# Attention and mixture-of-experts layer: shared expert's left-over channels as one full tile, router's products moved

**Profiler page.** One profiled execution on the slowest core, in us unless ns is written; L12 is line 12 of the kernel. 1 busy time (PEld: TensorE's weight loads), 2 busy tenths in 40 slices (PEclk: granted clock), 3 DMA queues, 4 the chain that ended last, 5 costly groups with the idle time before them and its releaser, 6 DMA issues.

```text
span 509.7 us, 13434 instructions
## 1 busy us (share of the span) xinstructions
PE 438.3 (86%) x4704; PEld 300.6 (59%) x4704; DVE 351.8 (69%) x1138; ACT 280.6 (55%) x689; POOL 207.2 (41%) x267
## 2 busy tenths in 40 slices
PE   1666989999999999999999999987547999999970
PEld 0344666776776766767767767654334666666640
DVE  4645467888888788888888887767744666666620
ACT  1255666867867867877778678652212443444430
POOL 3024343442442333334334423421017077877544
PEclk9988899999999999999999999997755999999995
DMA  6425328446335245255164583831514689954423
GB/s 195 145 85 154 121 93 258 127 137 211 106 109 184 98 140 165 89 168 161 68 192 122 166 264 122 279 100 61 169 57 135 194 236 244 281 110 83 61 33 32
DMA packets 76789, 73.31 MB, mean 144 GB/s; under 512 B 6110, under 2 KB 68424, under 8 KB 76744
## 3 DMA queue, kind: packets, MB, share of 16 engines
q1 hardware_dynamic: 70600, 64.22, 39.9%
q0 software_dynamic: 6144, 8.51, 9.3%
HBM read 47.26 MB, written 26.38 MB: 144 GB/s over the span
## 4 chain that ended last, share of the span: by engine, by line
PE 68%; DVE 12%; issue 6%; ACT 5%; DMA 4%; POOL 2%; SPq 1%; POOLq 0%; DVEq 0%; ACTq 0%
PE bank L688 7%; PE bank L428 6%; PE bank L547 6%; PE bank L460 6%; PE bank L473 6%; PE bank L429 6%; PE bank L430 5%; PE bank L663 5%; PE bank L485 3%; PE bank L563 3%; PE bank L676 3%; PE bank L445 2%; PE bank L446 2%; PE bank L464 2%; DMA q_st<-rows_d,slot_tok 2%
## 5 line engine op out<-in xcount | busy, mean ns | idle before, releaser
L870 POOL TENSOR_SCALAR_AFFINE_SELECT a_sq<-a_sq 128x512 f32<-128x512 f32 x128 | 81.2, 644 | 174.9 <-ACT a_sq L712 174.2
L712 ACT ACTIVATE a_sq<-bank 128x384 f32<-128x384 f32 x256 | 107.5, 511 | 15.1 <-PE bank L446 14.7
L688 PE MATMUL bank<-v_w,a_sq 128*128 128x256 f32 x160 | 42.1, 394 | 6.3 <-ACT v_w L814 6.3
L428 PE MATMUL bank<-x_hi,w_hi 128*128 128x256 f16 x128 | 37.4, 292 | 5.2 <-DVE x_lo L986 2.8
L460 PE MATMUL bank<-a_sq,v_w 128*32 128x256 f32 x512 | 41.3, 394 | 0.4 <-POOL a_sq L870 0.4
L429 PE MATMUL bank<-x_hi,w_lo 128*128 128x256 f16 x128 | 37.4, 292 | 0.0
L430 PE MATMUL bank<-x_lo,w_hi 128*128 128x256 f16 x128 | 37.2, 291 | 0.0
L688 PEld LDWEIGHTS bank<-v_w,a_sq 128*128 128x128 f32 x160 | 28.0, 191 | 14.8 <-issue 12.4
L925 POOL DMA_INDIRECT out_x<-v_w,idx_s x16 | 25.1, 1570 | 23.5 <-ACT v_w L824 19.5
L753 ACT CAST x_hi<-bank 128x512 f16<-128x512 f32 x16 | 9.4, 585 | 45.8 <-PE bank L473 45.8
L547 PE MATMUL bank<-wo_s,o_nt 128*128 128x256 f32 x128 | 33.0, 402 | 1.2 <-ACT o_nt L743 1.2
(11 more groups left out here) (196 smaller groups left out, 1278.7 us busy)
## 6 DMA issues: line engine op xcount, KB each, us to landing
k_stack_d<-k_hl SPq DMA_DIRECT2D x32, 256.0 KB, 2.5
q_st<-q_stack_d SPq DMA_DIRECT2D x32, 256.0 KB, 3.3
k_st<-k_stack_d SPq DMA_DIRECT2D x16, 512.0 KB, 4.5
w_gu<-in_wgu SPq DMA_DIRECT2D x16, 384.0 KB, 4.4
rows_d<-row SPq DMA_DIRECT2D x16, 320.0 KB, 3.0
x_all<-in_wgu SPq DMA_DIRECT2D x12, 384.0 KB, 4.1
x_all<-in_x SPq DMA_DIRECT2D x16, 256.0 KB, 4.6
q_stack_d<-q_hl SPq DMA_DIRECT2D x16, 256.0 KB, 2.1
```

The source lines that it names most:

```text
L428: pe.matmul(o, w[0], xx[0], start=first, stop=False)
L688: mm = pe.matmul(SUM[i], same[q % 2][j][:, 128 * i:128 * i + 128], e_o[k % 4], start=i == j and i % 2 == 0, stop=j == GROUP - 1, skip_grou ...
L712: sq = act.activation(a_sq[:, h % 8, :], S_BANK[h % 4][:, 0:384], ACT.Square)
L870: m = pool.affine_select(out=a, in_=a, pattern=[[0, 2], [0, 2], [1, P]], compare_op=ALU.is_ge, fill=0.0, base=0, channel_multiplier=-1)
```

**Starting point.**

- time, median of 3 runs: 512.12 us (511.15 to 512.17)
- profiled execution, its own time: 511.44 us
- profiled execution, span: 509.7 us
- mean granted TensorE clock: 0.939 of full speed
- TensorE matmuls busy: 438.3 us, 86%
- VectorE busy: 351.8 us, 69%
- ScalarE busy: 280.6 us, 55%
- GpSimd busy: 207.2 us, 41%

**Computes.**

```python
x = hidden + attention(layernorm(hidden))          # 16 batches x 256 tokens x 256 channels
xf = layernorm(x)
scores = softmax(xf @ gate_w.T)                    # 64 experts, top 6 are kept
...
shared = silu(xf @ shared_gate_w.T) * (xf @ shared_up_w.T) @ shared_down_w.T   # 192 channels
out = x + routed + shared
```

**Patch.** The left-over 64 channels of the shared gate projection and the 64 of the shared up projection become one full tile of 128 rows: gate in partitions 0 to 63, up in 64 to 127. Its matmuls stand with the gate projection, in that projection's bank (columns 256 to 511). A new VectorE stage, hidden_rest, multiplies the two halves of that tile across partitions; the product of the first 128 channels (hidden_shared) is 256 columns wide in place of 384. Tanh, the gated product and the two splits of the hidden tile (hs) are 512 columns wide in place of 384. The router's products (gate) take the fifth place in the order of the banks, in the bank of the gate projection, ahead of q; the up projection takes the ninth, behind k. The later stages of both move with them on ScalarE and VectorE. The weights of the three arrive in one transfer, in another order of columns, and hs is set to zero once, at the start.

```diff
@@ -78,11 +78,15 @@
 
 def padded(w):
 
-    out = np.zeros((P, 3, H), np.float32)
+    out = np.zeros((P, 2, H), np.float32)
     out[:, 0] = w[0:P]
     out[0:64, 1] = w[P:P + 64]
-    out[64:P, 2] = w[P:P + 64]
     return out
+
+
+def columns(sg, su, gate):
+
+    return np.concatenate([sg[:, 0:P], su[:, 0:P], sg[:, P:P + 64], su[:, P:P + 64], gate], axis=1)
 
 
 class Step:
...
@@ -277,7 +281,7 @@
         rows_t = rows_d[0:NT, :].rearrange("(b t p) h -> b p t h", t=2, p=P)
 
 
-        USES = ["xtr", "pos", "sg", "otr0", "otr1", "su", "q", "k", "gate", "ontr", "var", "wo",
+        USES = ["xtr", "pos", "sg", "otr0", "otr1", "gate", "q", "k", "su", "ontr", "var", "wo",
                 "vtr", "v", "so0", "so1", "x2tr", "cmp"]
         STAGE = {"xtr": 1, "q": 1, "k": 1, "var": 1, "vtr": 1, "v": 1, "otr0": -1, "otr1": -1, "ontr": -1,
                  "wo": -1, "x2tr": -1, "sg": -2, "su": -2, "gate": -2, "so0": -2, "so1": -2, "pos": -3, "cmp": -3}
...
@@ -548,21 +550,15 @@
                                        wo_s[:, c, :], start=c == 0, stop=c == 1)
                 mm.then_inc(sem("wo"), 1)
 
-            def shared_up(b, p, use, first):
+            def shared_up(b, p, use, *firsts):
 
                 bank_free(pe, b, use)
                 pe.wait_ge(sem("x2tr_read"), b + 1)
-                for c in range(2):
-                    cols = slice(first, first + P)
-                    split3(g_bank(use)[:, 0:T], (s_hi[:, c, cols], s_lo[:, c, cols]), (x2_hi[:, c, :], x2_lo[:, c, :]), c == 0, c == 1)
-
-                cols = slice(first + P, first + P + 64)
-                for c in range(2):
-                    for w, xx in ((s_hi, x2_hi), (s_lo, x2_hi), (s_hi, x2_lo)):
-                        for t in range(2):
-                            mm = pe.matmul(g_bank(use)[64 * t:64 * t + 64, T:T + P], w[:, c, cols], xx[:, c, 128 * t:128 * t + 128],
-                                           start=c == 0 and w is s_hi and xx is x2_hi, stop=c == 1 and xx is x2_lo,
-                                           tile_position=(0, 64 * t), skip_group_check=True)
+                for i, first in enumerate(firsts):
+                    for c in range(2):
+                        cols = slice(first, first + P)
+                        mm = split3(g_bank(use)[:, T * i:T * i + T], (s_hi[:, c, cols], s_lo[:, c, cols]), (x2_hi[:, c, :], x2_lo[:, c, :]),
+                                    c == 0, c == 1)
                 mm.then_inc(sem(use), 1)
 
             def shared_down(b, p, t):
@@ -570,8 +566,9 @@
                 if t == 0:
                     pe.wait_ge(sem("hs_lo"), b + 1)
                 o = g_bank(f"so{t}")[:, 0:H]
-                for part, cols in ((0, slice(128 * t, 128 * t + 128)), (1 + t, slice(T, T + P))):
-                    mm = split3(o, (hs_hi[:, cols], hs_lo[:, cols]), (wd_hi[:, part, :], wd_lo[:, part, :]), part == 0, part > 0)
+                for part in range(2):
+                    cols = slice(T * part + 128 * t, T * part + 128 * t + 128)
+                    mm = split3(o, (hs_hi[:, cols], hs_lo[:, cols]), (wd_hi[:, part, :], wd_lo[:, part, :]), part == 0, part == 1)
                 mm.then_inc(sem(f"so{t}"), 1)
 
             def gate(b, p):
@@ -607,9 +604,9 @@
                                            start=t == 0, stop=t == 1, tile_position=(0, 64 * half), skip_group_check=True)
                 mm.then_inc(sem("cmp"), 1)
 
-            ORDER = ((1, x_transposes), (0, scores, 0), (-3, count_before), (-2, shared_up, "sg", 0),
+            ORDER = ((1, x_transposes), (0, scores, 0), (-3, count_before), (-2, shared_up, "sg", 0, 2 * P),
                      (-1, attention_transposes, 0), (0, scores, 1), (-1, attention_transposes, 1),
-                     (-2, shared_up, "su", 192), (1, project_q), (1, project_k), (-2, gate), (0, values, 0),
+                     (-2, gate), (1, project_q), (1, project_k), (-2, shared_up, "su", P), (0, values, 0),
                      (-1, normalised_transposes), (0, values, 1), (0, scores, 2), (1, variances), (-1, output_projection),
                      (1, variance_transposes), (0, scores, 3), (1, project_v), (0, values, 2), (-2, shared_down, 0),
                      (-2, shared_down, 1), (-1, x2_transposes), (0, values, 3), (-3, compact))
...
@@ -755,7 +752,7 @@
             def shared_tanh(b, p):
                 act.wait_ge(sem("sg"), b + 1)
                 need(act, sem("sg_read"), b)
-                act.activation(th[:], g_bank("sg")[:, 0:T + P], ACT.Tanh, scale=0.5).then_inc(sem("th"), 1)
+                act.activation(th[:], g_bank("sg")[:], ACT.Tanh, scale=0.5).then_inc(sem("th"), 1)
 
             def hidden_high(b, p):
                 act.wait_ge(sem("su_read"), b + 1)
@@ -779,9 +776,9 @@
                                        bias=gneg[:, t:t + 1], accum_out=gsum[:, t:t + 1])
                 e.then_inc(sem("gate_read"), 1)
 
-            ORDER = ((1, x_high), (0, squares, 0), (0, squares, 1), (-2, shared_tanh), (0, squares, 2), (0, squares, 3), (-2, hidden_high),
-                     (1, high_and_square, "q", q_hl, q_sq), (1, high_and_square, "k", k_hl, k_sq), (-2, gate_exp),
-                     (-1, normalised_copy), (0, squares, 4), (0, out_copy, 0), (0, squares, 5), (1, variance_copy), (-3, token_hots),
+            ORDER = ((1, x_high), (0, squares, 0), (0, squares, 1), (-2, shared_tanh), (0, squares, 2), (0, squares, 3), (-2, gate_exp),
+                     (1, high_and_square, "q", q_hl, q_sq), (1, high_and_square, "k", k_hl, k_sq),
+                     (-1, normalised_copy), (-2, hidden_high), (0, squares, 4), (0, out_copy, 0), (0, squares, 5), (1, variance_copy), (-3, token_hots),
                      (0, squares, 6), (0, squares, 7), (-1, x2_high), (0, out_copy, 1))
 
             def body(s):
...
@@ -1076,13 +1074,20 @@
             def gated(b, p):
 
                 dve.wait_ge(sem("th"), b + 1)
-                dve.scalar_tensor_tensor(t1[:], th[:], 1.0, g_bank("sg")[:, 0:T + P], ALU.add, ALU.mult).then_inc(sem("sg_read"), 1)
+                need(dve, sem("hs_lo"), b)
+                dve.scalar_tensor_tensor(t1[:], th[:], 1.0, g_bank("sg")[:], ALU.add, ALU.mult).then_inc(sem("t1"), 1)
+
+            def hidden_rest(b, p):
+
+                plain_wait(dve, sem("ready"), b + 1)
+                need(dve, sem("t1"), b + 1)
+                dve.scalar_tensor_tensor(hs[0:64, T:2 * T], t1[0:64, T:2 * T], 0.5, g_bank("sg")[64:P, T:2 * T],
+                                         ALU.mult, ALU.mult).then_inc(sem("sg_read"), 1)
 
             def hidden_shared(b, p):
                 dve.wait_ge(sem("sg_read"), b + 1)
                 dve.wait_ge(sem("su"), b + 1)
-                need(dve, sem("hs_lo"), b)
-                dve.scalar_tensor_tensor(hs[:], t1[:], 0.5, g_bank("su")[:, 0:T + P], ALU.mult, ALU.mult).then_inc(sem("su_read"), 1)
+                dve.scalar_tensor_tensor(hs[:, 0:T], t1[:, 0:T], 0.5, g_bank("su")[:, 0:T], ALU.mult, ALU.mult).then_inc(sem("su_read"), 1)
 
             def negative_max(b, p):
                 dve.wait_ge(sem("gate"), b + 1)
@@ -1169,9 +1174,9 @@
                 tb = table[:].rearrange("p g b e -> p (g b e)")
                 dve.tensor_tensor(tb, tb, g_bank("cmp")[:, 0:256], ALU.add).then_inc(sem("cmp_read"), 1)
 
-            ORDER = ((1, x_low), (2, moments1), (-3, positions), (2, variance1), (-2, gated), (-1, denominators),
-                     (2, eps1), (-1, invert_denominators), (-1, divide), (-2, hidden_shared), (2, normalise1),
-                     (1, low, "q", q_hl), (-3, add_before), (-2, negative_max), (-3, digits), (1, low, "k", k_hl),
+            ORDER = ((1, x_low), (2, moments1), (-3, positions), (2, variance1), (-2, gated), (-1, denominators), (-2, hidden_rest),
+                     (2, eps1), (-1, invert_denominators), (-1, divide), (-2, negative_max), (2, normalise1),
+                     (1, low, "q", q_hl), (-3, add_before), (-3, digits), (1, low, "k", k_hl), (-2, hidden_shared),
                      (-2, softmax_sum), (-3, short_digits), (-3, one_hots), (-2, weights), (-2, top8), (-1, residual),
                      (1, norms), (-1, moments2), (-1, variance2), (-1, eps2), (-2, keep6), (1, invert_norms), (1, weigh_v),
                      (-1, normalise2), (-2, add_shared, 0), (-2, add_shared, 1), (-2, mark_chosen), (-2, choice),
```

More of the change, by code:

```diff
@@ L117, in plain_wait, with block_kernel @@
         eng.wait_ge(ready, 1)
-def block_kernel(nc, x, wq, wk, wv, wo, gamma, beta, wg, wgu, wdn, wsg, wsu, wsd, const, out):
+def block_kernel(nc, x, wq, wk, wv, wo, gamma, beta, wgu, wdn, ws, wsd, const, out):
     with ExitStack() as ctx:
@@ L162, in block_kernel @@
         s_lo = sb("s_lo", [P, 2, 448], F16)
-        wsd_s = sb("wsd_s", [P, 3, H])
-        wd_hi = sb("wd_hi", [P, 3, H], F16)
-        wd_lo = sb("wd_lo", [P, 3, H], F16)
+        wsd_s = sb("wsd_s", [P, 2, H])
+        wd_hi = sb("wd_hi", [P, 2, H], F16)
+        wd_lo = sb("wd_lo", [P, 2, H], F16)
```

(30 more changed lines are left out.)

**After the run.** Change in run time: +3.0%.

| | before | changed |
|---|---|---|
| median of 6 runs | 511.81 us (511.07 to 512.40) | 527.21 us (524.76 to 529.02) |
| span of the profiled execution | 509.7 us | 522.9 us |
| mean granted TensorE clock | 0.939 | 0.947 |
| TensorE matmuls busy | 438.3 us, 86% | 430.8 us, 82% |

The changed kernel is slower: the ratio is 1.0297, with a 95% interval of 1.0271 to 1.0322. Repeated beside seven runs of the kernel before (513.19 us), it took 530.86 us, a ratio of 1.0318 (1.0254 to 1.0381). The change did what it was to do for TensorE: 288 matmuls fewer, and 7.5 us less busy time. But TensorE now stands more often, waiting for VectorE.

A forecast was written before the change was run, and what follows sets the result against it. TensorE was taken to bound the kernel: 0.75 us of standing minus 0.26 us saved gives at most 0.5 us a batch, taken as 0.3 to 0.35, about 5 us over 15 batches: 517.0 us, range 509.0 to 521.5 us.

The forecast's parts named there:

- TensorE bounds the steady batch: In a steady batch of about 20 us, TensorE's matmuls follow one another almost without a gap, so its queue sets the time.
- The full tile saves 0.26 us a batch: Shared projections: six 256-column matmuls (0.66 us) replace narrow pairs costing 0.92 us, saving 0.26 us a batch, 4 us in all.
- The forecast's 0.46 us for the narrow pairs: Left-over half tile of each shared projection: six pairs of narrow matmuls take 0.46 us, from 206.48 to 206.94.
- The router's products stand about 0.75 us for the new product: Behind the second attention transposes, TensorE waits about 0.75 us a batch until VectorE's gate-up product frees the gate projection's bank.
- Elsewhere slack covers the rest: Wider tanh, product and copy, the exponential ahead of q's squares and the later hidden product were taken to cost nothing.
- 0.5 us a batch at most, so 0.3 to 0.35 us: Net loss per batch: 0.75 minus 0.26 us at most, lowered to 0.3 to 0.35 us, about 5 us over 15 batches.
- waits that the batch has anyway: Part of the 0.5 us may be caught by existing waits at the batch's ends, hence 0.3 to 0.35 us.
- the sum's own 0.49 us: The undiscounted loss per batch, 0.75 us of standing minus 0.26 us saved, which the forecast gave as 0.5 us.

**Why the prediction had the sign right and the size wrong.**

The time rose from 511.81 to 527.21 us, 15.4 us; the forecast was 517.0 us, with a range up to 521.5 us. **The main cause of the loss is VectorE's chain from the gated product to the divide, which frees the bank of q's projection. Before the change TensorE had the up projection to do while it waited for this chain. The change makes the chain longer by the new product of the gate and up halves, and puts the router's twelve short matmuls (0.35 us) in place of the up projection (1.28 us), which now comes behind k and lengthens the batch.** In a steady batch q starts 2.16 us behind the attention's second transposes in place of 1.77 us, 0.39 us more, and from q to the first values it takes 3.38 us in place of 3.07 us, 0.31 us more. Another 0.24 us are lost further on, where VectorE and GpSimd stand in each other's way, and 0.05 us ahead of the transposes; the sum is the 0.99 us between the two batches laid side by side (0.94 us as a mean of twelve). With the new order alone, no tile and no new product, q started at 1.77 us as before, but the stretch behind it grew to 3.83 us: the batch became 0.77 us longer and the kernel took 526.6 us. With the tile and its new product alone, in the old order, q started at 2.16 us and the stretch behind it stayed at 3.07 us: the batch became 0.43 us longer and the kernel took 518.2 us. With the whole change but the new product left out, q started at 1.77 us again, and the batch was 0.39 us shorter than in the changed kernel. The two costs don't simply add up, as the tile makes the up projection 0.45 us shorter where it stands behind q (3.83 to 3.38 us), and the 0.24 us appear only where the new order and the wider hidden tile come together.

- *TensorE bounds the steady batch.* Right for most of it, and wrong at the place that mattered. It followed its queue almost without a gap, but q started 0.06 us after the first divide had ended, before the change as after it: there VectorE already set the pace.
- *The full tile saves 0.26 us a batch.* The sign of TensorE's work was right and the size too small. Where the up projection stands behind q, the tile made it 0.45 us shorter; from the gate projection to the second transposes the batch became 0.05 us longer; together 0.40 us saved. The forecast's 0.46 us for the narrow pairs (counted not from a printed end but from the last full matmul's start plus the spacing of 0.11 us) holds the gap on the way into them, 0.09 us, but not the gap on the way back to the transposes, 0.09 us as well, and the transposes behind full matmuls are 0.06 us quicker. The Trainium skill, "TensorEngine Tiling (Array Packing)", Key Properties, says that changing the tiling mode drains TensorE and that different tiles can run in parallel. The trace agrees with both: a gap of 0.09 us into the pairs and one of 0.09 us out of them, and the two matmuls of a pair in 0.06 us. In the old order, though, the saving in the up projection was worth nothing, as q waited for VectorE all the same.
- *The router's products stand about 0.75 us for the new product.* They do: the trace shows 0.72 us idle, and they start 0.88 us later than they could. The new product took 0.42 us against the 0.41 us taken from another row. But the step from this stand to the cost of the batch failed: the forecast counted it in full and took TensorE to stand for nothing else. With the new product moved ahead of the denominators the stand became 0.22 us shorter, and the batch 0.12 us longer, as q followed the end of the chain. What the new product cost the batch is the 0.39 us that came back when it was left out.
- *"Elsewhere slack covers the rest".* This is the step that failed, twice. The forecast looked at the bank that changed hands and not at the next one in the queue, q's, which had no slack: with the up projection gone from in front of it, TensorE had nothing to do there, and with the order alone q stood for 0.74 to 0.76 us in every steady batch, where the whole loss was 0.77 us. The second failure is on VectorE. The later up projection brings GpSimd's split of the hidden tile (1.27 us) under VectorE's second one-hot, which then takes 1.65 us where its twin takes 0.69. Everything behind it is late, and the transposes of the normalised rows start 0.24 us later. With the split cut to 32 columns the one-hot took 0.73 us and the 0.23 us came back.
- *0.5 us a batch at most, so 0.3 to 0.35 us.* The discount for "waits that the batch has anyway" had no row behind it, and the measured loss is twice the "most". With the sum's own 0.49 us over 15 batches the forecast would have been 519.5 us, still inside its range. The right sign is in part luck: the stand that was priced at 0.75 us isn't what the batch pays, and what it does pay for, q's later start and the up projection behind q, wasn't in the sum.
- *The ends of the pipeline.* They were not costed. The last three batches became 3.8 us longer in the first pair of traces; in the last of them TensorE waits 2.68 us for the hidden tile's low part, at a place where it waited 1.12 us for ScalarE before. With the tile alone, in the old order, where the up projection is as early as before, they became 1.4 us longer. How much of the 3.8 us is this wait and how much the other waits there is open, as the granted clock differs between executions in just these stretches.

**What to carry to other kernels.**

When the order of a queue is changed, cost not only the wait of the piece that moved but also that of the piece behind it: what lay ahead of a consumer while its release was on the way was free, and a shorter piece in its place lays the wait bare. A queue without printed idle time can still be at another engine's limit: compare the consumer's start with the end of the operation that releases it. Of two waits on one chain only the later one counts. Give a bank next to work whose release is already long past, and put a long piece, not a short one, between an operation and the consumer that waits for the other engine's answer to it. A moved stage also moves its helpers on other engines, so look at what each of them will then run beside.

**What the runs showed of the hardware.**

- Which of VectorE and GpSimd waits depends on which comes first. In the changed kernel GpSimd's subtraction (both inputs in SBUF, 1.27 us) was under way first, and VectorE's one-hot, with two SBUF inputs, took 1.65 us instead of 0.69, as if it did its work only after the other's end. In the kernel with the new order but without the tile the one-hot came first and kept 0.684 us (median), and it was GpSimd's subtraction (384 columns wide there) that grew, to a median of 1.39 us, from 0.94 us in the kernel before. The timelines of VectorE and GpSimd in that kernel:

```profile
244.90 0.68 DVE L1162 TENSOR_TENSOR lo_hot<-pos_d,dig_lo 128x1024 f16<-128x1024 int16 x1
```

```profile
244.97 1.39 POOL L889 TENSOR_TENSOR hs_lo<-hs,hs_hi 128x384 f16<-128x384 f32 x1 [4.55 <-ACT hs_hi L763]
```

The Trainium skill, "SBUF — State Buffer", Who interferes with whom, says that a VectorE instruction with two SBUF inputs contends with a GpSimd instruction that reads SBUF, and that the order of issue, not the shape of the operation, decides which of the two blocks. Both traces agree: 1.65 us for the one-hot where it came second, 1.39 us for the subtraction where it did.
- A VectorE operation that reads partitions 0 to 63 of one operand and 64 to 127 of the other (64x256) took 0.42 us, like a 128x256 one (0.41 us): half the partitions saved nothing.
- Two profiled executions of the changed kernel differ by 7.0 us in span (522.9 and 529.9 us), while the steady period is 20.69 us in both. What moved was the start (the first batch begins at 85.2 and at 90.4 us) and the last three periods (47.1 and 50.0 us), where the granted clock, in stretches of 15 us from 340 to 385 us, was 1.00, 1.00 and 0.57 in one and 0.89, 0.83 and 0.73 in the other. How much of the difference is the clock isn't shown.
